# A Mamba block's last chunk: gate, turning and output product in two halves of time, D*u added by GpSimd

**Profile.** How to read it: one execution, slowest core, us unless ns; L and a number is a source line. 1 busy time by engine, 2 the same in 40 slices (tenths; PEclk the granted TensorE clock), 3 DMA queues, 4 the chain that set the end, 5 groups by cost and what they waited for, 6 DMA issues and landing times.

```text
span 437.6 us, 8976 instructions
## 1 busy us (share of the span) xinstructions
PE 417.5 (95%) x3604; PEld 305.6 (70%) x3604; DVE 360.5 (82%) x385; ACT 297.4 (68%) x425; POOL 340.4 (78%) x176
## 2 busy tenths in 40 slices
PE   8998799879999999999999999999999999999995
PEld 5545576657777767667777766667877777788774
DVE  3469778998786889898886889898877898899974
ACT  3459978596897654596888754487896677467520
POOL 2014976889799976789899986679889998799970
PEclk9999899999999999999999999999999999999999
DMA  7509610000266700020255700020245800010001
GB/s 265 203 3 334 244 49 0 1 2 5 17 208 196 211 1 18 9 73 3 9 172 185 220 0 1 25 72 1 8 117 197 264 3 25 25 49 2 1 0 49
DMA packets 29177, 35.80 MB, mean 82 GB/s; under 512 B 15184, under 2 KB 18000, under 8 KB 29136
## 3 DMA queue, kind: packets, MB, share of 16 engines
q1 hardware_dynamic: 29136, 35.23, 25.9%
HBM read 30.80 MB, written 4.42 MB: 80 GB/s over the span
## 4 chain that ended last, share of the span: by engine, by line
PE 82%; DVE 7%; ACT 5%; issue 4%; POOL 1%; DVEq 0%; POOLq 0%; ACTq 0%
PE dbu_ps L716 27%; PE y_ps L734 25%; PE work_ps L675 5%; PE work_ps L637 5%; DVE h L971 4%; PE work_ps L633 4%; PE work_ps L642 4%; DVE u L934 2%; PE work_ps L658 2%; PE work_ps L666 2%; PE work_ps L583 1%; PE work_ps L670 1%; POOL prod L554 1%; PE work_ps L626 1%; ACT d_a L872 1%
## 5 line engine op out<-in xcount | busy, mean ns | idle before, releaser
L554 POOL TENSOR_TENSOR prod<-h,c_rep 128x1024 f32<-128x1024 f32 x127 | 299.0, 2370 | 57.4 <-DVE h L971 55.6
L971 DVE TENSOR_TENSOR_SCAN h<-d_a,dbu_ps 128x512 f32<-128x512 f32 x256 | 296.6, 1205 | 48.0 <-PE dbu_ps L716 44.8
L872 ACT ACTIVATE d_a<-dt,a_neg 128x512 f32<-128x512 f32 x256 | 175.9, 718 | 59.1 <-DVE h L971 58.6
L716 PEld LDWEIGHTS dbu_ps<-diag,dtu_rows 64*128 64x128 f32 x2048 | 125.8, 188 | 58.6 <-issue 38.3
L716 PE MATMUL dbu_ps<-diag,dtu_rows 64*128 64x128 f32 x2048 | 149.0, 285 | 6.7 <-DVE h L971 5.6
L734 PE MATMUL y_ps<-ident,prod 128*128 128x128 f32 x1024 | 138.3, 279 | 0.0
L734 PEld LDWEIGHTS y_ps<-ident,prod 128*128 128x128 f32 x1024 | 112.7, 142 | 23.7 <-issue 12.1
L675 PE MATMUL work_ps<-yg_cols,w_out 128*128 128x512 f32 x64 | 33.0, 602 | 2.0 <-ACT yg_cols L854 2.0
L637 PE MATMUL work_ps<-w_z,xn 128*128 128x512 f32 x60 | 30.9, 605 | 0.7 <-ACT dt L840 0.7
L934 DVE SCALAR_TENSOR_TENSOR u<-work_ps,vec,u 128x511 f32<-128x511 f32 (+2 forms) x36 | 26.5, 737 | 5.9 <-ACT u L821 5.6
L633 PE MATMUL work_ps<-xn,w_x 128*128 128x512 f32 x48 | 25.5, 612 | 0.8 <-DVE u L934 0.8
(11 more groups left out here) (103 smaller groups left out, 264.1 us busy)
## 6 DMA issues: line engine op xcount, KB each, us to landing
c_rep<-c_dram SPq DMA_DIRECT2D x32, 512.0 KB, 4.7
diag<-diag_dram SPq DMA_DIRECT2D x48, 128.0 KB, 3.8
x_sb<-in_x_rows SPq DMA_DIRECT2D x4, 512.0 KB, 3.7
xt_sb<-in_x_cols SPq DMA_DIRECT2D x4, 512.0 KB, 3.4
diag_dram<-diag SPq DMA_DIRECT2D x16, 128.0 KB, 7.5
out_cols<-xt_sb SPq DMA_DIRECT2D x8, 256.0 KB, 2.0
diag<-in_ada_w SPq DMA_DIRECT2D x3, 512.0 KB, 6.9
w_x<-in_in_x_w SPq DMA_DIRECT2D x1, 512.0 KB, 7.3
```

Of the source, the lines that this page charges most:

```text
L554: nc.gpsimd.tensor_tensor(prod[:, g % RP].rearrange("p n t -> p (n t)"), h[:, g % RH].rearrange("p n t -> p (n t)"), c_rep[:, j, :], ALU.m ...
L716: op = nc.tensor.matmul(bank[:, k * P:(k + 1) * P], lhsT=rows[lane, k, :], rhs=diag[lane, (b * SETS + j) % RS, k].rearrange("p t n -> p (t ...
L872: nc.scalar.activation(d_a[:, i % RA, :], dt[:, q % RT, :], ACT.Exp, scale=a_neg[:, a_col:a_col + 1]).then_inc(da_ready, 1)
L971: nc.vector.tensor_tensor_scan(h[:, g % RH, n, :], d_a[:, i % RA, :], dbu, 0.0, ALU.mult, ALU.add).then_inc(scan_done, 1)
```

**Starting point.**

- time, median of 3: 439.92 us (439.04 to 440.05)
- profiled execution: its own time: 439.47 us
- profiled execution: span of the profile: 437.6 us
- TensorE, share of the span busy: 95%
- VectorE: 82%
- GpSimd: 78%
- ScalarE: 68%
- chain of waits, share on TensorE: 82%
- VectorE's last residual sum (line 957): starts 434.31, 0.75 us

**Reference program.**

```python
ada = silu(c) @ ada_w.T + ada_b;  shift, scale, gate = split(ada, 3)
xn = layernorm(x, ln_g, ln_b) * (1 + scale) + shift
x_in, z = split(xn @ in_proj_w.T, 2)
u = silu(causal_conv(x_in, conv_w, 4 taps) + conv_b)
dt_r, B, C = split(u @ x_proj_w.T, [64, 80])
dt = softplus(dt_r @ dt_proj_w.T + dt_proj_b);  A = -exp(A_log)
# for every step t:
h = h * exp(dt_t * A) + (dt_t * u_t) * B_t        # [DI, N] for each sequence
y_t = sum over n of h[:, n] * C_t[n]
# and then
y = (y + u * D_param) * silu(z)
out = x + gate * (y @ out_proj_w.T)
```

**Patch.** For the last chunk of the last sequence alone (`c == C - 1`, `b == last`): the D*u of this chunk is added by GpSimd to the product of group J - 3 = 5; the gate, the transposes after it, the copy and the output matmuls each run as two instructions or groups for 256 steps each. The turned halves go to two banks that held `dbu_ps` before. The other three chunks of the last sequence keep `y_start`.

```diff
+        def u_by_pe(b, c):
+            return b == last and c < C - 1
+        def skip_group(b):
+            return SKIP_J if b < last else J - 3
...
-                if b == last:
+                if u_by_pe(b, c):
                     put(q * PASS + 2, "pe", "y_start", b, c)
...
-                else:
+                elif c == C - 2:
                     put_stage(done + 1.1, "yt", c, b)
                     put(done + 2.3, "act", "yt", c, b)
+                else:
+                    for part in range(2):
+                        put(done + 1.1 + 0.1 * part, "pe", "yt_end", part)
+                        put(done + 2.3 + 0.1 * part, "act", "yt_end", part)
...
+        for part in range(2):
+            put(UNITS + SUM_LAG + 5 + 0.1 * part, "pe", "o_end", part)
...
+        end_bank = (spare[0], spare[2])
...
@@ GpSimd
-                    skips = j == SKIP_J and b < last
+                    skips = j == skip_group(b) and not u_by_pe(b, c)
...
@@ TensorE
+            def end(kind, part):
+                if kind == "yt_end":
+                    pe.wait_ge(gated, BATCHES * C + part)
+                    for k in half_k(part):
+                        op = nc.tensor.transpose(end_bank[part][:, k * P:(k + 1) * P], sz[:, last % 2, k, (C - 1) * P:C * P], ident[:])
+                    op.then_inc(made["yt"], 1)
+                else:
+                    pe.wait_ge(taken["yt"], nth("yt", C - 1, last) + part)
+                    for i in range(DC):
+                        op = nc.tensor.matmul(bank_of["o", i, last][:, half_t(part)], lhsT=w_out[:, C - 1, i * P:(i + 1) * P],
+                                              rhs=yg_cols[:, last % 2, C - 1, half_t(part)], start=False, stop=True,
+                                              skip_group_check=True)
+                        if part == 1:
+                            op.then_inc(made["o"], 1)
...
-                    elif j == 0 and b < last:
+                    elif j == 0 and not u_by_pe(b, c):
                         pe.wait_ge(gated, q - 1)
...
-                                                  start=(b < last and j == 0 and n == 0 and k == 0),
+                                                  start=(not u_by_pe(b, c) and j == 0 and n == 0 and k == 0),
...
@@ ScalarE
+                if kind == "yt_end":
+                    act.wait_ge(made["yt"], nth("yt", C - 1, last) + j)
+                    nc.scalar.copy(yg_cols[:, last % 2, C - 1, half_t(j)], end_bank[j][:, half_t(j)]).then_inc(taken["yt"], 1)
+                    return
...
@@ VectorE
+                        for part in range(2):
+                            k = slice(half_k(part).start, half_k(part).stop)
+                            nc.vector.tensor_tensor(both[:, k], sums[:, k], both[:, k], ALU.mult).then_inc(gated, 1)
```

More of the change, by code:

```diff
@@ L359, in mamba_block @@
                 put(-1 if b == 0 else (b * C - 1) * PASS + 2 * j + 5, "sp", "load_c", j, b)
-        for c in range(C):
+        for c in range(C - 1):
             for i in range(DC):
-                put(UNITS + (-14, -11.4, -6.4, SUM_LAG + 5)[c] + (1.4 if c < C - 1 else 0.1) * i, "pe", "o", i, last, c)
+                put(UNITS + (-14, -11.4, -6.4)[c] + 1.4 * i, "pe", "o", i, last, c)
+        for part in range(2):
+            put(UNITS + SUM_LAG + 5 + 0.1 * part, "pe", "o_end", part)
         for i in range(DC):
@@ L443, in loads_of, with half_k, half_t @@
             return sum(no % RS == slot for no in range(SETS, b * SETS))
+        end_bank = (spare[0], spare[2])
+        def half_k(part):
+            return range(part * KT // 2, (part + 1) * KT // 2)
+        def half_t(part):
+            return slice(part * T // 2, (part + 1) * T // 2)
         def multiply_dt_u(eng, on, c, b):
@@ L558, in _ @@
                         q = b * C + c
-                        pool.wait_ge(skip_bare, q + 1)
+                        pool.wait_ge(skip_bare, q + 1 if b < last else last * C + 1)
                         pool.wait_ge(du_scaled, q + 1)
@@ L675, in stage @@
                     op = nc.tensor.matmul(ps, lhsT=w_out[:, step, j * P:(j + 1) * P], rhs=yg_cols[:, b % 2, step, :],
-                                          start=first, stop=final)
+                                          start=first, stop=final, skip_group_check=(b == last))
                 if final:
                     op.then_inc(made[kind], 1)
+            def end(kind, part):
[12 more added lines that the diff above has]
+                            op.then_inc(made["o"], 1)
             for what in work_of("pe"):
-                if what[0] in made:
+                if what[0] in ("yt_end", "o_end"):
+                    end(*what)
+                elif what[0] in made:
                     stage(*what)
@@ L986, in _ @@
                     both = sz[:, b % 2, :, c * P:(c + 1) * P]
-                    nc.vector.tensor_tensor(both, y_ps[q % 2][:].rearrange("p (k d) -> p k d", k=KT), both, ALU.mult).then_inc(gated, 1)
+                    sums = y_ps[q % 2][:].rearrange("p (k d) -> p k d", k=KT)
+                    if q < BATCHES * C - 1:
+                        nc.vector.tensor_tensor(both, sums, both, ALU.mult).then_inc(gated, 1)
+                    else:
+                        for part in range(2):
+                            k = slice(half_k(part).start, half_k(part).stop)
+                            nc.vector.tensor_tensor(both[:, k], sums[:, k], both[:, k], ALU.mult).then_inc(gated, 1)
                 else:
```

**Outcome.** Change in run time: -0.2%.

The kernel after the change takes 438.72 us (median of 20 executions, 437.48 to 439.92), the kernel before, on the same occasions, 439.56 us. One of the 20 executions before took 684.59 us; the median is 439.55 without it. The ratio is 0.998 with a 95% interval of 0.9972 to 0.9988: 0.84 us or 0.2% faster. The granted clock of TensorE was 0.995 in the profile after and 0.996 before, so the clock does not explain a gain.

What follows compares the result with a forecast made beforehand. TensorE's 40 gapless transposes, then a final chain of single steps that nothing overlaps, were taken to set the end. Savings of 0.4 us before the chain and 0.4 net in it gave 0.8 us, so 439.1 us, range 438.2 to 440.0.

Steps and rivals of the forecast that it cites:

- The transposes saved: Before the final chain, TensorE does four transposes less: 4 x 0.113 = 0.45 us, counted as 0.4.
- The cut: Saving before the chain counted as 0.4 instead of 0.45 us, since only part of VectorE's last-product bound moves along.
- GpSimd's add is free where it stands: Last pass: 1.31 us add meets 0.93 us idle; last product ends near 427.9, needed near 428.4 less 0.45.
- The halves: Final chain: halved gate, turning, copy cost 0.44 + 0.43 + 0.38 instead of 0.70 + 0.67 + 0.59, giving back 0.7 us.
- The time given back: End of chain: the second output half's residual sum waits for the first's; 0.25 to 0.3 us returned.
- The matmuls of 256 columns: Output matmuls: 2.0 us kept; in the slower case, longer per column than those of 512, 0.5 us in all.
- strongest way to slower: Last sums and output matmuls: 1.31 us add lands whole, 256-column matmuls cost 0.5 us; 441.3 us; chance of slower 0.05.

**Why the prediction was right.**

Positions here count from a common early point, a GpSimd product about 118 us into the span ahead of which both kernels do the same work.

The main cause of the measured 0.84 us: TensorE's work without a gap sets when the last sums are complete, and four transposes less in it bring that moment forward by 0.45 us; and gate, turning and copy of the last chunk, which nothing covers, pass on their first half early, which brings the end of the residual sums forward by another 0.46 us. 0.45 + 0.46 = 0.91, against 0.84 in the medians and 0.85 between the traces; the stretch behind the last residual sum came out 0.06 us longer, within the rounding of the spans. The prediction had 0.4 + 0.4 = 0.8 us and 439.1 us; the kernel took 438.72 us. Of the 0.38 us between the two, 0.36 lie in the starting point (439.92, the median of three executions of the kernel before, where twenty gave 439.56); the saving itself was off by less than 0.1. The starting point is no step of the argument, and the range of 438.2 to 440.0 allowed for it.

- **The transposes saved count whole, 0.45 us.** Predicted 0.45 for TensorE, cut to 0.4 since VectorE's last product might not move along. It did move along: the scans ahead of it wait for TensorE (0.64 us in the trace after), and it ended at 310.58 us, before the change at 311.03. With the transposes put back and all else as after the change, the last sum ended at 311.85 us, against 311.41 with the change and 311.86 before it. The cut was not needed.
- **GpSimd's add is free where it stands.** Predicted so, since 1.31 us meet 0.93 us of idle time and 0.4 us more were left. Right in substance: with D*u left out altogether the last sum ended at 311.40 instead of 311.41. But the two times that the prediction compared were both misplaced. It let GpSimd's last product end near 427.9, 0.4 us later than before, and forgot that the scans feeding it come 0.45 us earlier; it ended at 309.10 us from the common point, and at 309.17 before the change (427.50 - 118.33), so no later. And it put TensorE's arrival at that product about 0.2 us too late, since it took 0.113 us for a transpose where 0.109 and one lag at the end of the row fit. The true margin is 0.32 us, where the prediction had almost none (427.9 against 428.4 - 0.45 = 427.95). The conclusion held because the larger of the two errors was on the cautious side. With no add at all the product ended at 308.71, 0.71 us ahead of TensorE. That the margin is small was shown too: with the add moved by one group, to GpSimd's last product, TensorE lost 0.70 us to it, and the kernel took 439.80 us against 439.73 for the kernel before.
- **The halves.** Predicted 0.44 + 0.43 + 0.38 us for the first halves of gate, turning and copy; measured 0.44 + 0.45 + 0.38. That makes the fixed part 0.18, 0.23 and 0.17 us (twice the half less the whole), where 0.1 to 0.2 was assumed. The output matmuls begin 1.40 us after the last sum instead of 2.10: 0.70 us, as predicted. The Trainium skill, page "VectorE: DVE Perf Modes", section "The TRN2 errata — SBUF-src ops pay a fixed extra latency per instruction", gives (N + 151)/0.96 ns for a float32 tensor_tensor add of N elements. An estimate from it is 691 ns for 512 and 424 ns for 256. The trace agrees: the gate took 0.69 us whole and about 0.42 us for each half, though it is a multiplication and reads one input from PSUM.
- **The time given back.** Predicted 0.25 to 0.3 us, because both output halves become complete in the last microsecond and VectorE's two residual sums then queue. Measured 0.70 - 0.46 = 0.24 us. With the matmuls ordered by output half, so that the first output was complete 0.4 us earlier, the stretch from the last sum to the last residual sum took 4.19 us instead of 4.41. That is 0.22 us less; the kernel took 438.50 us against 439.40 for the kernel before, a gain over the change that the times alone do not resolve. This wait is real, and the change as it stands leaves it there.
- **The matmuls of 256 columns.** The prediction's strongest way to slower let them cost 0.5 us in all, a price that no row bore out. Eight records of 256 columns take 1.99 us, and four of 512 took 1.98 to 2.00: nothing. The sum of that way, 441.3 us, took off only one of the two savings of 0.4 us; with both it would be 440.9.

With the halves undone and the rest kept, the steps from the last sum to the last residual sum took 4.87 us again instead of 4.41, while the last sum still ended at 311.42: the two savings are independent and add up.

The times alone could not have shown this split. With one part undone the ratio to the kernel before was 0.9997 (0.9988 to 1.0007) and 0.9998 (0.9989 to 1.0008), which is compatible with anything from a small loss to over half of the gain. It rests on stretches of the traces, counted from a common point, which agreed closely: the last sum ended between 311.40 and 311.42 us with the change and in the three runs that kept the four transposes out and did not move the add.

**What to carry to other kernels.**

A chain at the end that nothing overlaps can be cut in halves at the price of the fixed part of each instruction; here that part was about 0.2 us, 0.70 us came forward at the head of the chain, and 0.46 were left at its end. Look at what the halves do to the order in which the results become complete: if all are finished last, the engine behind them has its work queued, and the order of the producer (here by output, not by time) is worth as much attention as the cut. Work moved to an engine with idle time belongs ahead of that idle time: the same add, 1.26 us long, cost nothing in front of 0.92 us of idle time, with 0.71 us more until its last product was needed, and it cost 0.70 us behind that idle time. To read effects of tenths of a microsecond, count from an event in the trace behind the start-up, since here two executions were 0.85 us apart before the kernels differed at all.

**What the runs showed of the hardware.**

- Seven profiled executions reached the same product between 117.48 and 118.78 us, with equal work up to there. Between the profiles before and after, 0.6 of the 0.85 us had already arisen by one VectorE instruction of the conv in the prologue (20.94 and 20.35 us). What in the start-up varies was not looked into.
- A VectorE product (float32, 128x512, both inputs in SBUF) takes 0.69 us. With GpSimd's add beside it (428.08 against 427.59 to 428.85), after the add had been moved by one group, the first of the two took 1.32 us and the second 0.68. VectorE's scans, one input of which is in PSUM, showed no such stretch beside GpSimd's products and adds: 2.33 us for two in every run. The Trainium skill, page "GPSIMD Engine Reference", section "Specifications", says that GpSimd's SBUF interfaces are shared with VectorE, with contention for VectorE instructions that have two SBUF inputs; this row agrees. The longer product did not lengthen the run, since TensorE came to it later still: its 16 last transposes took 1.98 us without a gap.
